# Row maxima of a causal attention placed by estimated time instead of by count

**Profiler page.** The page is one execution under the profiler, slowest core; times in us unless marked ns, Lnnn a source line. Parts: engine busy times, 40 slices in busy tenths (PEclk is TensorE's granted clock), DMA queues, the critical chain, the costliest instruction groups (busy, mean ns, idle before and its releaser), DMA issues. The chain is left out here.

```text
span 2378.6 us, 46660 instructions
## 1 busy us (share of the span) xinstructions
PE 2178.4 (92%) x17834; PEld 1050.8 (44%) x17835; DVE 1626.1 (68%) x2499; ACT 1402.1 (59%) x2757; POOL 201.0 (8%) x262
## 2 busy tenths in 40 slices
PE   8779999999999999999999999999979499999990
PEld 5434433344433343444334444333258366666650
DVE  5376988988899788898888899981038333333336
ACT  3314676778788688778778778877645211111115
POOL 1000000000000000000000000000005511111110
PEclk9855998999999899999989999987567599999995
DMA  7623221224332224311102200000044211111116
GB/s 259 230 75 106 68 67 60 73 74 125 96 92 66 67 68 94 83 44 56 40 28 79 59 25 7 7 6 6 1 146 151 79 42 44 44 48 45 44 40 212
DMA packets 145010, 175.80 MB, mean 74 GB/s; under 512 B 29632, under 2 KB 106960, under 8 KB 144816
## 3 DMA queue, kind: packets, MB, share of 16 engines
q1 hardware_dynamic: 134848, 152.30, 21.4%
q0 software_dynamic: 9984, 20.99, 2.8%
HBM read 81.99 MB, written 92.27 MB: 73 GB/s over the span
## 5 line engine op out<-in xcount | busy, mean ns | idle before, releaser
L677 ACT ACTIVATE a_p<-a_st_ps 128x512 f32<-128x512 f32 (+3 forms) x2304 | 1172.8, 560 | 425.3 <-PE a_st_ps L613 208.3
L692 DVE TENSOR_REDUCE a_part_max<-a_mx_ps 128x2 f32<-128x1024 f32 (+3 forms) x1152 | 1274.4, 1133 | 214.8 <-PE a_mx_ps L576 135.2
L633 PE MATMUL a_ot_ps<-a_p,a_v 128*32 128x256 f32 (+1 forms) x8704 | 736.2, 413 | 24.5 <-ACT a_o L667 24.5
L613 PE MATMUL a_st_ps<-a_q,a_k 52*128 52x512 f32 (+3 forms) x2304 | 605.8, 505 | 3.9 <-ACT a_p L677 3.8
L595 PE MATMUL a_mx_ps<-a_k,a_q 52*128 52x512 f32 (+3 forms) x2304 | 502.4, 423 | 43.6 <-POOL a_v L504 21.9
L613 PEld LDWEIGHTS a_st_ps<-a_q,a_k 52*128 52x128 f32 x2304 | 241.1, 194 | 498.4 <-ACT a_p L677 473.9
L633 PEld LDWEIGHTS a_ot_ps<-a_p,a_v 128*32 128x32 f32 x8704 | 177.1, 111 | 354.1 <-issue 205.0
L595 PEld LDWEIGHTS a_mx_ps<-a_k,a_q 52*128 52x128 f32 x2304 | 240.3, 198 | 78.7 <-DVE a_part_max L692 52.2
L1286 ACT ACTIVATE e_act_gate<-e_gate_ps 128x512 f32<-128x512 f32 x71 | 42.4, 597 | 338.8 <-PE e_gate_ps L1230 338.8
L1317 DVE TENSOR_TENSOR e_hidden<-e_up_ps,e_act_gate 128x512 f32<-128x512 f32 x71 | 49.1, 692 | 184.8 <-PE e_up_ps L1230 184.8
L508 POOL DMA_DIRECT2D maxima<-a_max_turned x32 | 23.7, 740 | 1335.6 <-DVE a_max_turned L709 1297.9
(11 more groups left out here) (136 smaller groups left out, 1129.0 us busy)
## 6 DMA issues: line engine op xcount, KB each, us to landing
table_x<-a_zeros SPq DMA_DIRECT2D x37, 1032.0 KB, 6.3
w<-L_ffn_W SPq DMA_DIRECT2D x24, 512.0 KB, 3.9
e_xs<-table_x SPq DMA_DIRECT2D x71, 129.0 KB, 2.4
q_parts<-p_parts SPq DMA_DIRECT2D x16, 512.0 KB, 3.4
k_parts<-p_parts SPq DMA_DIRECT2D x16, 512.0 KB, 2.9
a_q<-q_parts SPq DMA_DIRECT2D x64, 128.0 KB
a_k<-k_parts SPq DMA_DIRECT2D x64, 128.0 KB
o_heads<-a_o SPq DMA_DIRECT2D x32, 256.0 KB, 5.3
```

Of the source, the lines that this page charges most:

```text
L613: last = nc.tensor.matmul(st_ps[:, u % SLOTS_ST, q0:CH], k_sb[rows, hp, k0:k0 + P].bitcast(F32R), q_sb[n % SLOTS_Q][rows, hp, q0:CH].bitca ...
L633: last = nc.tensor.matmul(ot_ps[32 * h:32 * h + 32, q0:q1], v_sb[:, b, VW * h:VW * h + 32], probs[s % SLOTS_P][:, h, q0:q1], start=(b == 0 ...
L677: nc.scalar.activation(probs[s % SLOTS_P][:, h, q0:CH], st_ps[:, (s * HPG + h) % SLOTS_ST, q0:CH], ACT.Exp).then_inc(probs_ready, 1)
L692: nc.vector.tensor_reduce(part_max[:, :, hp, j, kc], mx_ps[m % 2][:, :, 0:width], AX.X, ALU.max).then_inc(max_reduced, 1)
```

**Starting point.**

- time, median of 3 (lowest to highest): 2376.1 us (2368.68 to 2378.16)
- the profiled execution's own time, its span: 2380.45 us, 2378.6 us
- busy share of the span: TensorE matmul, weight load: 92%, 44%
- busy share: VectorE, ScalarE, GpSimd: 68%, 59%, 8%
- mean granted TensorE clock: 0.901
- reductions of maxima (L692): 1152, 1274.4 us busy
- exponentials (L677): 2304, 1172.8 us busy

**Task.**

```python
attn = jnp.einsum('bhqd,bhkd->bhqk', q, k) / jnp.sqrt(jnp.float32(hd))
attn = attn + bias[None, :, None, :]
masked = jnp.where(causal[None, None], attn.astype(jnp.float32), jnp.finfo(jnp.float32).min)
probs = jax.nn.softmax(masked, axis=-1)
out = jnp.einsum('bhqk,bhkd->bhqd', probs, v)
...
x = x + _layernorm(_L0_attn_ref(_layernorm(x, axis=-1), L0_attn_Wq, L0_attn_Wk, L0_attn_Wv, L0_attn_Wo), axis=-1)
x = x + _layernorm(_L0_ffn_ref(_layernorm(x, axis=-1), L0_ffn_Wr, L0_ffn_br, L0_ffn_W1, L0_ffn_W3, L0_ffn_W2), axis=-1)
```

**Patch.** The places of the maxima are no longer counted in half steps but on an axis of estimated time. Every half step gets a weight (its scores, its masks, and the products with V of the step before), every unit of maxima gets a weight too, and the units are spread so that their summed weights advance evenly along the summed weights of the half steps. The deadlines are on the same axis: the margin ahead of each chunk becomes 10000 of these weights instead of 10 half steps. The instructions themselves, the order of the units and the buffers are the same.

```diff
--- before.py
+++ after.py
@@ -373,7 +373,7 @@
 SLOTS_Q = 5
 SLOTS_K = NCH + 2
 AHEAD = 2
-MARGIN = 10
+MARGIN = 10000
 
 
 def step0(n):
@@ -394,18 +394,58 @@
     return n // NCH * GROUP_UNITS + sum(len(max_units(c)) for c in range(n % NCH))
 
 
+def first_query(n, b):
+
+    return max(0, b - TPC * (n % NCH)) * P
+
+
+def half_weight(n, b, half, before):
+
+
+    width = CH - first_query(n, b)
+    weight = 110 + width // 2 + (130 if b >= TPC * (n % NCH) else 0)
+    if before is not None:
+        q0, q1 = max(first_query(*before), half * CH // 2), (half + 1) * CH // 2
+        weight += 250 + 7 * (q1 - q0) // 4 if q0 < q1 else 0
+    return weight
+
+
+def unit_weight(n, i):
+
+    kc, j, hp = max_units(n % NCH)[i]
+    return 70 + 2 * ((j + 1) * P if kc == n % NCH else CH)
+
+
+def bisect_right(places, x):
+
+    return sum(1 for place in places if place <= x)
+
+
 def max_plan():
 
 
-    deadlines = [(2 * step0(n) - MARGIN, max_unit0(n + 1)) for n in range(AHEAD, CHUNKS)]
-    at, done = 0, max_unit0(AHEAD)
+    starts, at = {}, [0]
+    before = None
+    for n in range(CHUNKS):
+        starts[n] = at[-1]
+        for b in range(chunk_steps(n % NCH)):
+            for half in range(2):
+                at.append(at[-1] + half_weight(n, b, half, before))
+            before = (n, b)
+    done = [0]
+    for n in range(CHUNKS):
+        for i in range(len(max_units(n % NCH))):
+            done.append(done[-1] + unit_weight(n, i))
+    deadlines = [(starts[n] - MARGIN, max_unit0(n + 1)) for n in range(AHEAD, CHUNKS)]
+    here, m = 0, max_unit0(AHEAD)
     after = {}
     while deadlines:
-        knot = max(deadlines, key=lambda d: (d[1] - done) / (d[0] - at))
-        for m in range(done, knot[1]):
-            after.setdefault(at + (m - done) * (knot[0] - at) // (knot[1] - done), []).append(m)
+        knot = max(deadlines, key=lambda d: (done[d[1]] - done[m]) / (d[0] - here))
+        for unit in range(m, knot[1]):
+            place = here + (done[unit] - done[m]) * (knot[0] - here) // (done[knot[1]] - done[m])
+            after.setdefault(bisect_right(at, place) - 1, []).append(unit)
         deadlines = [d for d in deadlines if d[0] > knot[0]]
-        at, done = knot
+        here, m = knot
     return after
```

**Predicted.** The prediction took TensorE to bound the attention stage, where the change acts. Gains of 6 us (waits for VectorE) and 6 us (first group), minus 2 us returned, made 10 us less: 2366 us, range 2332 to 2396 us.

**Outcome.** Change in run time: +4.2%.

| | before | after |
|---|---|---|
| time, median | 2372.7 us | 2478.7 us |
| ratio to before (95% interval) | | 1.042 (1.035 to 1.049) |
| the profiled execution's own time, its span | 2380.45 us, 2378.6 us | 2460.8 us, 2459.0 us |
| mean granted TensorE clock | 0.901 | 0.884 |
| TensorE waiting for queries, 200 us to the end of the last reduction | 0.2 us | 27.3 us |

The change makes the kernel 4.2% slower. The ratio compares fast runs alone: one run after, of 2514.4 us, is left out of it as slow. No engine has more instructions; TensorE waits more and runs at a lower clock for longer.

The account below looks back on a forecast made before the run.

Parts of the forecast that it names:

- No new wait: Attention stage, TensorE-bound: moving a maximum changes nothing where TensorE is the limit; only existing waits can be won back.
- 6 us from TensorE's waits for VectorE: Chunk ends and first group, 200 to 1650 us: 6 of the 11.6 us TensorE idled for VectorE's reductions would go.
- 6 us in the first group: First group, VectorE busy 19.99 of 20 us: an estimated 6 us gained from reductions following one another more evenly.
- 2 us for moved maxima: Narrow half steps at chunk ends had some slack, so the maxima moved from them return perhaps 2 us of the gain.
- The strongest way to the other side: Chunk ends with fewer maxima idle TensorE; clock falls at five more, 7 us each: 2401 us; chance of slower 0.23.
- the dip at 805 us: Clock granted at 0.63 around 800 us; such a dip costs some 7 us, 12 reductions in 20 us against 17.

**Why the prediction was wrong.**

**What made the change slow.** First, three waits for a load that the plan does not know of. The queries of chunk n + 4 are loaded when chunk n begins, since they need the buffer that chunk n - 1 has used; the new plan runs ahead of that three times, at the first maxima of chunks 12, 20 and 28, and TensorE, in program order, stands still for 9.3, 9.3 and 8.7 us. In each wait the clock falls to 1.2 GHz, and it stays there for 11, 31 and 31 us behind it. With a sixth buffer, and nothing else changed, the slowdown fell from 4.2% to 2.1%; the kernel before with three such waits and nothing else was 2.3% slower. Second, the clock falls at the starts of chunks, where narrow half steps got two maxima fewer. With six buffers the mean granted clock was 0.884 to 0.898 and the trace had nine falls there from chunk 7 to 30, where the kernel before has three; with six buffers and narrow half steps weighted like full ones it was 0.903 to 0.924 with four falls, and the kernel took 0.9975 of the time before (0.993 to 1.002). Third, and smaller, the maxima are spread unevenly, some 15 to 20 us in these chunks; this last kernel still has it, and makes it good by a higher clock than the 0.889 to 0.909 of the kernel before. That the unevenness costs this much was worked out from counts and from what the waits and the clock leave over; no run took it away by itself. In the trace of the change, chunks 7 to 30 took 86.6 us longer: 27 us of waits, an estimated 40 us of clock (0.42 of the 96 us more at the lower level outside the waits) and some 19 us that are neither.

The Trainium skill describes such a wait in "TensorE: Matmul & The Clock Gate", section "HAM oscillation — how this bites in real kernels": a wait for a DMA lowers the array's clock, and the next work starts cold. This trace agrees: the granted clock was 0.50 from 1000 to 1020 us, behind the second wait, which ended at 998.17 us. The same page of the Trainium skill, section "Step-by-step: what each phase is for", says that matmuls stay in program order. The trace agrees here too: the products with V, which need nothing of the queries' load, started at 998.89, right behind the maximum that had waited.

**No new wait.** This step failed. The prediction held that moving a maximum changes nothing where TensorE is the limit, and that its waits for other engines can only be won back; it looked at the waits before and asked which would shrink, and put new ones at nothing. The runs showed 27.3 us of new waits, and the clock that falls in them. A plan that places work earlier has to be held against everything that the earlier work needs. TensorE waited only 0.2 us for queries before, because the first maximum of these three chunks stood six half steps behind the release of the load; it moved seven half steps forward. The rows of the kernel before for chunk 12, the issue of its load and its first maximum:

```profile
586.08 0.68 SPq L436 DMA_DIRECT2D a_q<-q_parts  x1
...
596.25 0.50 PE L595 MATMUL a_mx_ps<-a_k,a_q 52*128 52x512 f32 x2 [0.19 <-DMA a_q<-q_parts]
```

10.2 us lie between them and TensorE already waited 0.19; after the change the load took 9.3 us from its issue to the first matmul behind it. The lead was used up before already.

**6 us from TensorE's waits for VectorE.** The prediction counted on 6 of the 11.6 us that TensorE waited for VectorE's reductions. The direction was right and the size half of it: they fell to 8.6 us, 3 us less.

**6 us in the first group.** It counted on 6 us more in the first eight chunks, from a more even plan. Chunk 7 began at 500.1 instead of 506.3 us, but chunks 4 to 6 had 13.6 us at the lower clock instead of 27.3; at 0.42 of that time lost (8.6 us in 20.5, from a chunk that took 79.1 us with such a stretch and 70.5 us without), the difference is 6 us. So this gain is not shown.

**2 us for moved maxima.** It put 2 us on the maxima that narrow half steps give up and others take. Too small. From the starts of the exponentials after, a full half step at full clock takes 1.02 us with no maximum, 1.25 with one, 1.71 with two, 2.22 with three: a second costs 0.46 us, and one left out gives back only 0.23. One to each half step is the cheapest spread, and the change leaves it. From chunk 7 to 30 its plan has 43 half steps with two maxima, 12 with three and 79 with none; before there were 10 with none and 854 with one. That is an estimated 43 x 0.46 + 12 x 0.97 - 69 x 0.23 = 16 us, against the 19 us that are neither waits for queries nor clock.

**The strongest way to the other side.** The prediction named it rightly, and gave it too little weight (slower at 0.23): lighter chunk ends, five falls of the clock more at 7 us each, 2401 us. The trace after has seven falls at chunk starts where the one before has three. With six buffers, where the waits are gone, there were nine, and 157 us at the lower level against 55: six falls more, which at 0.42 are 43 us or 7 us each, from 1 to 19 us for a single one, and the slowdown was 2.1%, some 45 us. So number and mean price were near. The working of the price was not: 12 reductions in 20 us against 17 give 5.9 us, and the dip at 805 us that it was read from cost 8.6 us.

**What stays open.** Whether the waits and the light chunk ends add up: taking the waits away brought 2.1% beside light ends and 3.7% with the narrow half steps filled, but the gap is little more than the uncertainty. And how far from a chunk's end the two maxima may be moved: in the kernel before, moved about four half steps away, they cost 0.5% (1.000 to 1.010) with a clock no lower than before (0.884 to 0.914 against 0.889 to 0.909); moved to the middle of a chunk they cost 2.9%, of which a part comes from crowding three maxima into one half step there. So fewer maxima around a chunk's start do not bring down the clock of a run in every plan.

**What to carry to other kernels.**

A plan that lets one kind of work run ahead needs a bound on both sides: the deadline by which it is used, and the release of what it reads; check each placed unit against the load that feeds it, and against the buffer that this load waits for. Work with a deadline far off can also keep TensorE's clock up where the other work is thin: here the clock fell four times instead of nine with the maxima back in the narrow half steps. So "less work in a short step" is no gain in itself. Before work is spread unevenly, read from the trace what a step costs with none, one and two of it.

**What the runs showed of the hardware.**

The clock fell with no long idle stretch before it. In the timeline after, at the start of chunk 15, the clock fell at 902.83 us, and the longest idle time just before is 0.74 us:

```profile
902.79 1.08 PE L673 MATMUL a_ot_ps<-a_p,a_v 128*32 128x256 f32 x8 [0.74 <-ACT a_o L707]
...
904.40 0.63 PE L635 MATMUL a_mx_ps<-a_k,a_q 52*128 52x512 f32 x2
...
906.56 0.63 PE L635 MATMUL a_mx_ps<-a_k,a_q 52*128 52x512 f32 x2
```

From 904.40 to 906.56 a full half step takes 2.16 us, against 1.24 us at full clock. Once low, the clock can stay so under work that leaves TensorE no gap in the records: it was 0.50 with TensorE busy for 20.00 of 20 us from 980 us in the changed kernel with six query buffers. The same program is granted a different clock from run to run, which shows in the spread: in nineteen runs on one chip the kernel before ranged from 2367 to 2407 us, with a mean granted clock from 0.909 to 0.889.
